# Output projection in four single tiles, and the end of a chunk begun earlier, in a bidirectional Mamba kernel

## The chip, the cores and the metric

The kernel runs on one core of one Trainium2 chip. The metric is the device time of one launch in microseconds (us). Engines: PE is the matrix engine (PEld its weight loads), DVE the vector engine, ACT the scalar engine, POOL GpSimd, SP the engine that issues most DMAs.

## The reference, cut to what matters

16,000 tokens (64 sequences of 250, after three frames are spliced into one token) get width 128. Each token row h0 is normalised to z, a forward and a backward Mamba block of inner width 256 and 16 states run over z, and two layer norms follow.

```python
h = tok(x, weight, bias)                        # (64, 250, 128): h0
z = layernorm(h)
f = mamba(z, forward weights)                   # in_proj, conv, silu, x_proj, softplus, scan, gate, out_proj
b = flip(mamba(flip(z), backward weights))
q = layernorm((f + b) * 0.5 + z) * ln_g + ln_b  # the shortcut with z, its statistics and norm
h1 = h + q
out = h1 + ffn(layernorm(h1))                   # for these shapes the ffn returns its input
# inside mamba, per channel d, state n and time t:
#   h[t] = exp(delta[t] * A) * h[t-1] + delta[t] * B[t] * x[t];   y[t] = sum_n C[t] * h[t]
```

## The kernel before, in words

**Tiling.** Two sequences (500 tokens) make a chunk; there are 32 chunks. A chunk has two phases, d = 0 forward and d = 1 backward, and a phase has 16 steps k = 0 to 15: a pair of states (r = k // 2) for one half of the 256 channels (db = k % 2). Step n of 1024 runs over one tile of 128 channels x 2 states x 500 tokens.

**One step on the engines.** ACT makes the decay `da` (two exponentials, `decay(n + 3)` at step n, so three steps ahead). PE fills the step's PSUM tile `g_ps` (`fill_g(n + 1)` at step n; it waits until scan n - 1 has freed the tile). DVE scans it (`scan(n)`, L976). POOL multiplies by C (`times_c(n - 1)` at step n, L874). PE sums the states (`add_up(n - 3)` at step n, eight matmuls with the identity). For r = 0, 1, 3, 5 the filled tile holds B alone, spread by two matmuls, and DVE multiplies by u (`times_b`, L963) ahead of the scan; for r = 2, 4, 6, 7 ACT has made the products (`make_w`, L670) and PE only turns them, with eight matmuls.

**Order.** Each engine's queue is written out by hand: in every step, the engine first does its part of the step above and then whatever a table of constants puts at that (phase, step). `CONV`, `GATES`, `XPROJ` and so on make the inputs of the next phase; the second and third constant lines of the diff place the end of a chunk. In a step PE's order is: `fill_g`, work for the next phase, transposes, output projection, tokens, `add_up`. ACT's is: `decay`, copies, `make_w`, norms.

**Two small PSUM banks.** All PE work but `g_ps` and the sums goes through two banks `m_ps`, taken in turn by a list of jobs (`all_jobs`). A job may write its bank when the job two places before it has been copied out (`bank` waits on `drained`). Before the change the jobs at the end of a forward phase are: y0, y1, turn, ut0, ut1, tail0, tail1; next come the convolutions of the following phase. In the middle of a phase they are conv0, conv1, gate0, gate1, xproj, bt, dt0, dt1, y0, y1.

**The end of a chunk c.** Its y is gated in the first half of the next chunk (steps 10 and 11 of d = 0). `out_proj(c, part)` (L450) computes two of the four tiles of 125 tokens per call with eight matmuls; ACT copies it out halved (`out_half`, L688) into `s`. In the phase d = 1 that follows, POOL adds z (`add_z`, L879), DVE takes statistics (`statistics(1, ..)`, L949), POOL makes the factors (`power`, L822 to L829), ACT normalises (`norm_q`, L694, four activations), POOL does the rest of the norm and the shortcut (`residual`, L886 to L890), DVE takes statistics again, POOL makes factors, ACT normalises (`norm_out`, L705) and SP stores.

Of the kernel before, what the change touches and what calls it, by code (L numbers as in the profile page):

```python
# [10 lines left out]
SEQS, T, DM = 64, 250, 128  # L11
# [6 lines left out]
PHASES = 2 * NCH  # L18
TP, NT = 125, 4
# [22 lines left out]
CONV, GATES, XPROJ, DT, SOFTPLUS, BT, Y0, Y1, U0, U1, UT0, UT1, PARTS, GATED0, GATED1 = 0, 4, 5, 6, 7, 6, 8, 9, 9, 10, 12, 13, 7, 10, 11  # L42
YT = (2, 3)

TURN, TAIL0, TAIL1, TOKENS = (0, 11), (0, 13), (0, 15), (1, 15)
STATS_Z, POW_Z, NORM_Z = (0, 1), (0, 3), (0, 7)
ADD_Z, STATS_Q, POW_Q, NORM_Q = (1, 6), (1, 7), (1, 8), (1, 9)
RESIDUAL, STATS_OUT, POW_OUT, NORM_OUT, STORE = (1, 10), (1, 12), (1, 13), (1, 15), (1, 15)

# [51 lines left out]
def all_jobs():  # L103


    jobs = [("tokens", 0, 0), ("turn", 0, 0)] + [j for _, j in front_jobs(0)]
    jobs += [("ut", 0, 0), ("ut", 0, 1), ("tokens", 1, 0)]
    for m in range(PHASES):
        i, d = divmod(m, 2)
        steps = front_jobs(m + 1) if m + 1 < PHASES else []  # L110
        steps += [(Y0, ("y", m - 1, 0)), (Y1, ("y", m - 1, 1))] if m > 0 else []
        steps += [(UT0, ("ut", m + 1, 0)), (UT1, ("ut", m + 1, 1))] if m + 1 < PHASES else []
        steps += [(TURN[1], ("turn", i + 1, 0))] if TURN[0] == d and i + 1 < NCH else []
        steps += [(TAIL0[1], ("tail", i - 1, 0))] if TAIL0[0] == d and i > 0 else []
        steps += [(TAIL1[1], ("tail", i - 1, 1))] if TAIL1[0] == d and i > 0 else []
        steps += [(TOKENS[1], ("tokens", i + 2, 0))] if TOKENS[0] == d and i + 2 < NCH else []
        jobs += [j for _, j in sorted(steps, key=lambda s: s[0])]
    return jobs + [("y", PHASES - 1, 0), ("y", PHASES - 1, 1), ("tail", NCH - 1, 0)]
# [17 lines left out]
def audio_tower_kernel(nc, x_t, tok_w, tok_b, dirs, ln_g, ln_b, eye, eye3, minus_eye, out):  # L136


    with ExitStack() as ctx:  # L139
# [22 lines left out]
        outw = sb("outw", [128, 2, 2, DM])  # L162
# [112 lines left out]
        def wait_drained(eng, *j):  # L275
            eng.wait_ge(drained[bank_of(*j)], drained_at(*j))
# [62 lines left out]
        def _(pe):  # L339
            def bank(*j):  # L340

                if JOB[j] >= 2:
                    pe.wait_ge(drained[bank_of(*j)], drained_at(*j) - 1)
                return m_ps[bank_of(*j)]
# [94 lines left out]
                y_skip(p, db)  # L439
                y_turn(p, db)  # L440

            def out_proj(c, part):

                for n in range(4):
                    wait_drained(pe, "y", 2 * c + n // 2, n % 2)
                m = bank("tail", c, part)
                for j in range(2):
                    at = (2 * part + j) * TP
                    for n in range(4):
                        mm = pe.matmul(m[0:TP, j * DM:(j + 1) * DM], yg[n // 2][:, n % 2, at:at + TP],  # L450
                                       outw[:, n // 2, n % 2, :], start=n == 0, stop=n == 3)
                mm.then_inc(job_filled, 1)

            def last_proj(d):

# [76 lines left out]
            for m in range(PHASES):  # L532
                i, d = divmod(m, 2)
                front = m + 1 < PHASES
                for k in range(UNITS):
                    n = UNITS * m + k
                    if 1 < n and n + 1 < TOTAL:
                        fill_g(n + 1)
                    if front:
                        if CONV <= k < CONV + 4:  # L540
                            conv(m + 1, (k - CONV) // 2, (k - CONV) % 2)
                        if k == GATES:
                            gates(m + 1, 0)
                            gates(m + 1, 1)
                        if k == XPROJ:
                            xproj(m + 1)
                        if k == BT:
                            turn_b(m + 1)
                        if k == DT:
                            dt_proj(m + 1, 0)  # L550
                            dt_proj(m + 1, 1)
                    if m > 0 and k == Y0:
                        y_back(m - 1, 0)
                    if m > 0 and k == Y1:
                        y_back(m - 1, 1)
                    if front:
                        if k == UT0:
                            turn_u(m + 1, 0)
                        if k == UT1:
                            turn_u(m + 1, 1)  # L560
                    if i + 1 < NCH and (d, k) == TURN:
                        turn(i + 1)
                    if i > 0 and (d, k) == TAIL0:
                        out_proj(i - 1, 0)
                    if i > 0 and (d, k) == TAIL1:
                        out_proj(i - 1, 1)
                    if i + 2 < NCH and (d, k) == TOKENS:
                        tokens(i + 2)
                    if n >= LAG:
                        add_up(n - LAG)  # L570
# [11 lines left out]
        def _(act):  # L582
# [173 lines left out]
            for m in range(PHASES):  # L756
                i, d = divmod(m, 2)
                front = m + 1 < PHASES
                for k in range(UNITS):
# [26 lines left out]
                            ut_copy(m + 1, 1)  # L786
                    if i + 1 < NCH and (d, k) == TURN:
                        zt_copy(i + 1)
                    if i > 0 and (d, k) == TAIL0:
                        out_half(i - 1, 0)  # L790
                    if i > 0 and (d, k) == TAIL1:
                        out_half(i - 1, 1)
                    for op in w_ops(W_ACT, m, k):
                        make_w(*op)
# [338 lines left out]
```

## Time and profile before

| what | value |
|---|---|
| three runs | 3234.64 to 3235.70 us, median 3235.68 us |
| the profiled execution | 3230.57 us, its span in the trace 3228.5 us |
| busy share of the span | DVE 93%, ACT 93%, PE 91%, POOL 91%, PEld 69% |
| mean granted clock of the matrix engine | 0.964 |

Busy shares near each other say that no engine alone is the limit all the time; which wait ends last has to be read from each stage.

### The profile page before, as it was taken

The page shows a single profiled execution, that of the slowest core. Times are in us where ns is not written, and L with a number is a line of the kernel's source. Part 1 is how long each engine was busy: PE and PEld are TensorE (multiplying, and loading weights), DVE is VectorE, ACT ScalarE, POOL GpSimd, SP SyncE. Part 2 cuts the span into 40 slices and gives each one's busy share as a digit, 9 for nine tenths or more (in the row PEclk, how much of TensorE's full clock was granted, in tenths as well). Part 3 has the DMA queues.
Part 4 walks back from the last instruction along what each step waited for, and adds up shares of the span by engine and source line. Part 5 has one row for each costly group of instructions (what it writes and reads, how often), then busy time and mean ns, then how long its engine had stood idle before and what let it go on. Part 6 is the DMA issues. An engine that isn't in the chain of part 4 may idle for free. (4 is left out here: it accounts for less than half of the span.)

```text
span 3228.5 us, 53223 instructions
## 1 busy us (share of the span) xinstructions
PE 2932.0 (91%) x18304; PEld 2233.1 (69%) x18304; DVE 3015.3 (93%) x2473; ACT 2999.4 (93%) x5626; POOL 2935.3 (91%) x1817
## 2 busy tenths in 40 slices
PE   7899999999999999999999999999999999999886
PEld 4676776776767767677677677676776776776765
DVE  5999999999999999999999999999999999999998
ACT  6999999999999999999999999999999999999995
POOL 4899999999999999999999999999999999999996
PEclk8999999999999999999999999999999999999998
DMA  3223222223222232222222222322222322222221
GB/s 90 95 78 99 92 92 92 90 86 98 93 86 91 84 99 92 92 92 82 93 92 92 92 92 78 99 92 92 92 79 97 96 95 90 87 84 99 87 88 58
DMA packets 102212, 290.52 MB, mean 90 GB/s; under 512 B 11376, under 2 KB 36155, under 8 KB 101947
## 3 DMA queue, kind: packets, MB, share of 16 engines
q1 hardware_dynamic: 101947, 287.12, 27.2%
q8 instruction: 150, 2.46, 0.3%
q14 instruction: 115, 0.94, 0.1%
HBM read 276.84 MB, written 10.24 MB: 89 GB/s over the span
## 5 line engine op out<-in xcount | busy, mean ns | idle before, releaser
L874 POOL TENSOR_TENSOR hc<-hc,c_all 128x1000 f32<-128x1000 f32 x1022 | 2343.1, 2312 | 214.3 <-DVE hc L976 213.9
L976 DVE TENSOR_TENSOR_SCAN hc<-da,g_ps 128x1000 f32<-128x1000 f32 x1024 | 2244.2, 2225 | 130.3 <-PE g_ps L348 60.3
L726 ACT ACTIVATE da<-delta,a_neg 128x498 f32<-128x498 f32 x2048 | 1331.3, 699 | 4.6 <-DVE hc L976 3.8
L348 PEld LDWEIGHTS y_ps<-ident,hc 128*125 128x125 f32 x8192 | 1049.1, 194 | 272.2 <-issue 182.4
L348 PE MATMUL y_ps<-ident,hc 128*125 128x128 f32 x8192 | 1117.6, 281 | 18.3 <-POOL hc L874 17.2
L670 ACT ACTIVATE w<-ut,bt 125x256 f32<-125x256 f32 x2048 | 891.9, 496 | 0.5 <-ACT bt L651 0.2
L348 PE MATMUL g_ps<-ident,w 125*128 125x125 f32 x4096 | 566.7, 284 | 225.3 <-DVE hc L976 214.1
L348 PEld LDWEIGHTS g_ps<-ident,w 125*128 125x128 f32 x4096 | 463.2, 146 | 272.6 <-DVE hc L976 251.4
L963 DVE TENSOR_TENSOR g_ps<-u,g_ps 128x1000 f32<-128x1000 f32 x512 | 608.4, 1188 | 39.1 <-PE g_ps L489 22.5
L381 PE MATMUL m_ps<-zt,convw 128*128 128x500 f32 x1024 | 475.8, 587 | 1.1 <-DVE a_neg L1007 1.1
L381 PEld LDWEIGHTS m_ps<-zt,convw 128*128 128x128 f32 x1024 | 189.9, 191 | 153.8 <-issue 124.1
L711 ACT ACT_TABLE_LOAD x191 | 245.1, 1283 | 3.4
L488 PE MATMUL g_ps<-dbl,pick 96*128 96x500 bf16 x512 | 199.0, 389 | 7.1 <-DVE hc L976 6.9
L489 PE MATMUL g_ps<-dbl,pick 96*128 96x500 bf16 x512 | 196.5, 384 | 0.0
L851 POOL TENSOR_TENSOR u<-delta,xc 128x500 f32<-128x500 f32 x128 | 159.2, 1244 | 0.8 <-ACT delta L643 0.8
L625 ACT ACTIVATE gate<-m_ps 128x500 f32<-128x500 f32 x128 | 75.2, 587 | 74.7 <-PE m_ps L390 74.7
L390 PE MATMUL m_ps<-zt,inw 128*128 128x500 f32 x256 | 123.0, 601 | 11.7 <-ACT xc L618 11.7
L404 PE MATMUL m_ps<-dbl,dtw 8*128 8x500 f32 x256 | 132.4, 622 | 0.1
L427 PE MATMUL m_ps<-xc,skipw 128*128 128x500 f32 x256 | 128.5, 584 | 0.0
L450 PEld LDWEIGHTS m_ps<-outw,yg 128*125 128x125 f32 x992 | 115.4, 187 | 15.1 <-ACT ut L657 10.1
L450 PE MATMUL m_ps<-outw,yg 128*125 128x128 f32 x992 | 120.5, 275 | 5.6 <-ACT ut L657 5.6
L397 PE MATMUL m_ps<-xc,xpw 128*104 128x500 f32 x256 | 117.8, 581 | 0.0
(76 smaller groups left out, 2159.5 us busy)
## 6 DMA issues: line engine op xcount, KB each, us to landing
c_all<-c_rows SPq DMA_DIRECT2D x512, 500.0 KB, 3.6
xin<-x_t SPq DMA_DIRECT2D x32, 375.0 KB, 7.5
out<-out_sb SPq DMA_DIRECT2D x31, 250.0 KB
c_rows<-dbl SPq DMA_DIRECT2D x64, 31.2 KB, 1.6
c_all<-f_conv_w SPq DMA_DIRECT2D x1, 512.0 KB
c_all<-b_conv_w SPq DMA_DIRECT2D x1, 512.0 KB
out<-out_sb SPq DMA_DIRECT2D x2, 125.0 KB
hc<-f_in_w SPq DMA_DIRECT2D x1, 128.0 KB
```

The source lines that it names most:

```text
L348: return pe.matmul(dst, src, ident[0:rows, 0:rows], start=first, stop=last, is_transpose=True, skip_group_check=True)
L381: mm = pe.matmul(columns(m), convw[d][:, k, db * 128:(db + 1) * 128], moving, start=k == 0, stop=k == TAPS - 1)
L450: mm = pe.matmul(m[0:TP, j * DM:(j + 1) * DM], yg[n // 2][:, n % 2, at:at + TP], outw[:, n // 2, n % 2, :], start=n == 0, stop=n == 3)
L488: pe.matmul(g[:, LEAD:BANK], pick[:, 2 * r, :], upper(dbl[p % 2][0:K2, :]), start=True, stop=True)
L489: pe.matmul(g[:, BANK:BANK + TC], pick[:, 2 * r + 1, :], upper(dbl[p % 2][0:K2, :]), start=True, stop=True).then_inc(b_filled, 1)
L670: op = act.activation(w[w_index(p, r) % WRING][:, e, j, :], ut[p % 2][:, j, :], ACT.Copy, scale=bt[p % 2][:, j, 2 * r + e:2 * r + e + 1])
L711: act.add_instruction(mybir.InstLoadActFuncSet(name=nc.get_next_instruction_name(), act_func_set_id=which, ins=[], outs=[]))
L726: op = act.activation(states(da[n % RING])[j].rearrange("p (s t) -> p s t", s=SC)[:, :, 1:T], steps, ACT.Exp, scale=a_neg[:, p % 2, db, 2 ...
L851: pool.tensor_tensor(u[p % 2][:, db, :], delta[p % 2][:, db, :], xc[p % 3][:, db, :], ALU.mult).then_inc(u_ready, 1)
L874: pool.tensor_tensor(hc, hc, c_all[:, pair % CRING].rearrange("p n t -> p (n t)"), ALU.mult).then_inc(hc_ready, 1)
L963: dve.tensor_tensor(g, u[p % 2][:, db, :].unsqueeze(1).broadcast_to([128, 2, TC]), g, ALU.mult).then_inc(dbx_ready, 1)
L976: dve.tensor_tensor_scan(h[n % HRING][:], da[n % RING][:], across(g_ps[n % 2]), 0.0, ALU.mult, ALU.add).then_inc(scanned, 1)
```

## The change

The output projection is issued as four single tiles at steps 12 to 15 of the forward phase (before: two tiles at step 13, two at step 15). In steps 12 and 13 the order on PE is: turn of u for half 0, tile 0, then (step 13) tile 1, turn of u for half 1; the job list becomes y0, y1, turn, ut0, tail0, ut1, tail1. ACT copies the halves at step 14 and at step 0 of the backward phase (before: 13 and 15). The work of the backward phase moves: adding z from step 6 to 1, its statistics from 7 to 2, the factors from 8 to 3, the norm on ACT from 9 to 5, the residual from 10 to 6, the second statistics from 12 to 10, their factors from 13 to 12. The last norm and the store stay at step 15. No instruction is added or dropped.

```diff
-TURN, TAIL0, TAIL1, TOKENS = (0, 11), (0, 13), (0, 15), (1, 15)
+TURN, TAIL, TOKENS = (0, 11), ((0, 12), (0, 13), (0, 14), (0, 15)), (1, 15)
+OUT0, OUT1 = (0, 14), (1, 0)
 STATS_Z, POW_Z, NORM_Z = (0, 1), (0, 3), (0, 7)
-ADD_Z, STATS_Q, POW_Q, NORM_Q = (1, 6), (1, 7), (1, 8), (1, 9)
-RESIDUAL, STATS_OUT, POW_OUT, NORM_OUT, STORE = (1, 10), (1, 12), (1, 13), (1, 15), (1, 15)
+ADD_Z, STATS_Q, POW_Q, NORM_Q = (1, 1), (1, 2), (1, 3), (1, 5)
+RESIDUAL, STATS_OUT, POW_OUT, NORM_OUT, STORE = (1, 6), (1, 10), (1, 12), (1, 15), (1, 15)
...
-        steps += [(UT0, ("ut", m + 1, 0)), (UT1, ("ut", m + 1, 1))] if m + 1 < PHASES else []
+        steps += [(UT0, ("ut", m + 1, 0))] if m + 1 < PHASES else []
         steps += [(TURN[1], ("turn", i + 1, 0))] if TURN[0] == d and i + 1 < NCH else []
-        steps += [(TAIL0[1], ("tail", i - 1, 0))] if TAIL0[0] == d and i > 0 else []
-        steps += [(TAIL1[1], ("tail", i - 1, 1))] if TAIL1[0] == d and i > 0 else []
+        steps += [(TAIL[1][1], ("tail", i - 1, 0))] if TAIL[1][0] == d and i > 0 else []
+        steps += [(UT1, ("ut", m + 1, 1))] if m + 1 < PHASES else []
+        steps += [(TAIL[3][1], ("tail", i - 1, 1))] if TAIL[3][0] == d and i > 0 else []
...
-            def out_proj(c, part):
+            def out_proj(c, tile):
+                part, j = divmod(tile, 2)
+                if tile == 0:
+                    for n in range(4):
+                        wait_drained(pe, "y", 2 * c + n // 2, n % 2)
+                m = bank("tail", c, part)
                 for n in range(4):
-                    wait_drained(pe, "y", 2 * c + n // 2, n % 2)
-                m = bank("tail", c, part)
-                for j in range(2):
-                    at = (2 * part + j) * TP
-                    for n in range(4):
-                        mm = pe.matmul(m[0:TP, j * DM:(j + 1) * DM], yg[n // 2][:, n % 2, at:at + TP],
-                                       outw[:, n // 2, n % 2, :], start=n == 0, stop=n == 3)
-                mm.then_inc(job_filled, 1)
+                    mm = pe.matmul(m[0:TP, j * DM:(j + 1) * DM], yg[n // 2][:, n % 2, tile * TP:(tile + 1) * TP],
+                                   outw[:, n // 2, n % 2, :], start=n == 0, stop=n == 3)
+                if j == 1:
+                    mm.then_inc(job_filled, 1)
...
                         if k == UT0:
                             turn_u(m + 1, 0)
+                    if i > 0 and (d, k) in TAIL:
+                        out_proj(i - 1, TAIL.index((d, k)))
+                    if front:
                         if k == UT1:
                             turn_u(m + 1, 1)
...
-                    if i > 0 and (d, k) == TAIL0:
+                    if i > 0 and (d, k) == OUT0:
                         out_half(i - 1, 0)
-                    if i > 0 and (d, k) == TAIL1:
+                    if i > 0 and (d, k) == OUT1:
                         out_half(i - 1, 1)
```

## Rows read from the trace of the kernel before

**Rows 1.** Waits over the whole span: us in total, times, longest us.

```profile
DVE hc L976 <- PE g_ps L348: 60.3, 34, 1.9
DVE stats L949 <- POOL s L890: 20.6, 30, 0.7
POOL hc L874 <- DVE hc L976: 213.9, 237, 7.2
```

**Rows 2.** Timeline, end of a forward phase: start us, us, engine, line, operation, [idle before].

```profile
1561.66 8.62 DVE L976 TENSOR_TENSOR_SCAN hc<-da,g_ps 128x1000 f32<-128x1000 f32 x4
1564.86 0.60 PE L348 MATMUL m_ps<-ident,u 128*125 128x128 f32 x4
1565.18 0.58 ACT L607 ACTIVATE zt<-m_ps 128x500 f32<-128x500 f32 x1
...
1567.65 0.59 ACT L657 ACTIVATE ut<-m_ps 125x512 f32<-125x512 f32 x1
...
1568.38 1.98 PE L450 MATMUL m_ps<-outw,yg 128*125 128x128 f32 x16 [0.20 <-ACT ut L657]
...
1570.20 1.04 PE L348 MATMUL y_ps<-ident,hc 128*125 128x128 f32 x8
1570.46 0.38 ACT L688 ACTIVATE s<-m_ps 125x256 f32<-125x256 f32 x1 [0.54 <-PE m_ps L450]
1570.74 1.30 ACT L726 ACTIVATE da<-delta,a_neg 128x498 f32<-128x498 f32 x2
1571.07 1.02 PE L348 MATMUL g_ps<-ident,w 125*128 125x125 f32 x8
...
1572.22 2.24 DVE L976 TENSOR_TENSOR_SCAN hc<-da,g_ps 128x1000 f32<-128x1000 f32 x1 [1.94 <-PE g_ps L348]
...
1573.03 0.38 PE L489 MATMUL g_ps<-dbl,pick 96*128 96x500 bf16 x1
...
1574.38 1.18 DVE L963 TENSOR_TENSOR g_ps<-u,g_ps 128x1000 f32<-128x1000 f32 x1
```

**Rows 3.** Timeline, steps 4 to 8 of the backward phase that follows.

```profile
1589.69 1.96 PE L390 MATMUL m_ps<-zt,inw 128*128 128x500 f32 x4 [0.23 <-ACT xc L618]
...
1593.07 1.21 DVE L963 TENSOR_TENSOR g_ps<-u,g_ps 128x1000 f32<-128x1000 f32 x1 [0.48 <-PE g_ps L489]
...
1594.87 0.56 ACT L636 ACTIVATE dbl<-m_ps 104x500 f32<-104x500 f32 x1
...
1596.53 0.22 ACT L651 ACTIVATE bt<-m_ps 125x64 f32<-125x64 f32 x1
...
1597.90 1.14 PE L348 MATMUL y_ps<-ident,hc 128*125 128x128 f32 x8
1598.88 1.02 PE L348 MATMUL g_ps<-ident,w 125*128 125x125 f32 x8
...
1600.03 0.84 DVE L949 BATCH_NORM_STATS2 stats<-s 125x6 f32<-125x128 f32 x4
...
1601.21 4.33 DVE L976 TENSOR_TENSOR_SCAN hc<-da,g_ps 128x1000 f32<-128x1000 f32 x2
```

**Rows 4.** Timeline, steps 9 to 13 of that backward phase.

```profile
1608.64 1.63 ACT L694 ACTIVATE s<-s,shift,rstd 125x128 f32<-125x128 f32 x4
...
1609.65 1.07 PE L348 MATMUL g_ps<-ident,w 125*128 125x125 f32 x8 [1.97 <-DVE hc L976]
...
1613.69 1.93 PE L348 MATMUL g_ps<-ident,w 125*128 125x125 f32 x8 [1.40 <-DVE hc L976]
...
1616.46 0.87 DVE L949 BATCH_NORM_STATS2 stats<-s 125x6 f32<-125x128 f32 x4 [0.69 <-POOL s L890]
```

**Rows 5.** Two stretches: us, busy of PE, PEld, DVE, ACT, POOL, granted clock, DMA.

```profile
1562.00:1576.00 14.00, 11.77 (x102) 11.04 (x101) 11.92 (x7) 13.04 (x28) 13.07 (x7) 1.00 0.33 111
1609.00:1619.00 10.00, 7.95 (x48) 7.66 (x49) 9.14 (x14) 8.67 (x18) 9.84 (x8) 0.66 0.17 53
```

**Rows 6.** Groups by line: busy us, mean ns of one, idle before.

```profile
L879 POOL TENSOR_TENSOR s<-s,z 125x512 f32<-125x512 f32 x31 | 39.6, 1279 | 0.0
```

More of the change, by code:

```diff
@@ L562, in _ @@
                         turn(i + 1)
-                    if i > 0 and (d, k) == TAIL0:
-                        out_proj(i - 1, 0)
-                    if i > 0 and (d, k) == TAIL1:
-                        out_proj(i - 1, 1)
                     if i + 2 < NCH and (d, k) == TOKENS:
@@ L788, in _ @@
                         zt_copy(i + 1)
-                    if i > 0 and (d, k) == TAIL0:
+                    if i > 0 and (d, k) == OUT0:
                         out_half(i - 1, 0)
-                    if i > 0 and (d, k) == TAIL1:
+                    if i > 0 and (d, k) == OUT1:
                         out_half(i - 1, 1)
```

## The prediction

> **What bounds the kernel now.** I read the waits first, then the timeline of one chunk. DVE is the engine to follow: its scans run back to back, and only three waits of it return in every chunk. The total of waits shows two of them, a scan that waits for PE's filling of g_ps, and statistics that wait for POOL [rows 1]. The timeline places them. At the end of the forward phase scan 15 starts at 1572.22 after 1.94 us of idling [rows 2]. In the backward phase `times_b(6)` waits 0.48 us for PE [rows 3], and the second statistics wait 0.69 us for the residual [rows 4]. That is 3.11 us a chunk. About 30 of the 32 chunks have the whole pattern, so 93 us are all that a better order of work could win on DVE. A new wait on DVE costs its full length; one on another engine costs what reaches DVE.
>
> **The end of the forward phase.** The change removes no PE work: both versions put two tiles between `fill_g(13)` and `fill_g(15)`, only their places differ. What changes is what PE waits for. By the new list of jobs, tile 0 goes into the bank of the turn of z, and tile 2 into the bank of tiles 0 and 1. I follow PE from the transposes of u at 1564.86 [rows 2].
>
> Pitches from [rows 2]: eight matmuls of a tile pair 1568.38 to 1570.20, so 0.91 a tile; `add_up` 1570.20 to 1571.07, 0.87; a fill of eight the same 0.87, although shown as 1.02; a transpose of u 0.60 less that overlap, 0.45. PE starts 0.14 after an ACT copy ends (1568.24 to 1568.38), ACT 0.10 after PE (1570.36 to 1570.46), DVE 0.13 after a fill (1572.09 to 1572.22). ACT neighbours overlap by 0.10 (1570.84 against 1570.74).
>
> - Tile 0 waits for the copy of zt, over at 1565.76: start 1565.90, about 0.6 after PE is free. Queued behind it: `add_up(9)`, then `fill_g(14)` at 1565.90 + 0.91 + 0.87 = 1567.68, done 1568.70. Scan 14 starts at 1568.83. It was due at 1568.04 (four scans in 8.62, the last 2.24 long): 0.79 late where it was on time before.
> - Tile 1 at 1568.55, transposes of u for half 1 at 1569.46, `add_up(10)` 1569.91, `fill_g(15)` 1570.78, done 1571.80. Scan 15 at 1571.93, only 0.29 earlier than the 1572.22 of before.
> - Tile 2 waits for the copy of tiles 0 and 1. In ACT's queue that copy now stands behind the copy of u (which waits for the transposes, over at 1570.06, so 1570.16) and a decay: 1570.16 + 0.49 + 1.20 + 0.38 = 1572.23, tile 2 at 1572.37. PE was free at 1571.65: 0.72 lost. Behind it are `add_up(11)` at 1573.28 and the fill for step 0 at 1574.15. That fill takes 0.60 (1571.07 to 1573.41 less 2 x 0.87), so 1574.75, and `times_b(0)` starts at 1574.88.
>
> Before, `times_b(0)` started at 1574.38. So this part **costs 0.50 us** a chunk instead of winning 1.94. Bounds: with no wait on a bank at all PE's own work still gives scan 15 at about 1571.34 and `times_b(0)` at 1573.57, a win of 0.81; with both waits half as long again, a loss of 1.2. I take 0.50, since every item of the sum is a row of this very stage.
>
> **Backward phase, steps 1 to 8.** `add_z` (1.28 us [rows 6]) at step 1 falls into time in which POOL waits for scans: 237 times, 0.9 us each [rows 1]. These are the steps in which DVE does a `times_b` of 1.18 and a scan of 2.24 for one product of POOL's; steps 0 to 3 are four such in a row, so it costs nothing. Without that cover it would be 1.28. The factors at step 3 go into the same slack.
>
> Statistics take 1.18 (1600.03 to 1601.21 [rows 3]) and now come after scan 2. They delay scans 3 to 7, and `fill_g(5)`, which waits for scan 3. PE's gates then start 1.18 later, less the 0.23 that they waited for xc and less the overlap 0.15: 1590.5. Before, `times_b(6)` started 3.38 after them; now it starts at 1593.88. It is due at 1592.59 + 1.18 = 1593.77. The wait of 0.48 shrinks to 0.11.
>
> Next is `norm_q`, put at step 5 of ACT. It takes 1.63 [rows 4], 1.54 from its start to the next start. Behind it in ACT's queue are a decay and the copy of bt. For that copy PE waits: `dt1` takes bt's bank, two jobs on. Gates to the copy of dbl took 5.18, from there to the copy of bt 1.66, its length is 0.22, from its end to `add_up` 1.15, then 0.98 to `fill_g(8)` at 1598.88 [rows 3]. So the new times are dbl 1595.68, bt 1595.68 + 1.66 + 1.54 = 1598.88, `add_up` 1600.25, `fill_g(8)` 1601.23, done 1602.25, scan 8 at 1602.38. Scan 8 is due 6.96 after `times_b(6)`, 1600.84. **A new wait of 1.54**: before, the statistics between scans 7 and 8 covered PE here. Bounds: 0 if PE gains 1.5 somewhere, 1.63 the whole norm; I take 1.54 because without the norm fill and scan would meet within 0.01.
>
> The residual (three operations like `add_z`, 3.8 us) waits on POOL for `norm_q` until about 1597.4. `times_c(6)` behind it is read by `add_up(6)` three steps later; that covers it. So the 0.69 of the second statistics goes. Scan 8 at 1602.38 instead of 1601.21 is +1.17, less 0.69: this part **costs 0.48**. Moving the second factors and leaving the store where it is costs nothing; the products of C, and through them SP's loads of c_all, become free no later than before. No DMA is added.
>
> **Steps 10 to 13.** In this stage PE idled 1.97 and 1.40 us and then ran eight matmuls in 1.93 instead of 1.02 [rows 4]; the granted clock of the stretch is 0.66 [rows 5], so it stood at 1.2 GHz for 6.8 of 10 us and at 2.4 for the rest. That cost nothing, because the second statistics and their wait (1.9 together) lay between scans 12 and 13 and gave PE time. Now the statistics stand at step 10, scans 11 to 15 follow without a break, and PE idles 1.2 longer ahead of `fill_g(13)`. At full clock PE needs 0.87 + 0.45 + 0.87 = 2.2 a step against 2.13 of a scan. At the lower level one step can be up to 2.2 late, less some 0.2 of slack. Bounds 0 (the clock stays) and 2.0; I take **0.7**, as the low stretch will cover only part of steps 12 and 13.
> The Trainium skill (TensorE: Matmul & The Clock Gate, HAM oscillation) says that gaps between bursts of matmuls throw PE back to the lower clock and asks for work that keeps it fed; by that the term of this part is above zero, and the rows agree that the clock was lower right after the 1.97 us gap.
>
> **The sum.** 0.50 + 0.48 + 0.70 = 1.68 us a chunk, 30 chunks: 50.4 us. The profiled execution took 3230.57, so 3281.0 in its terms; it lies 5.1 below the median of the three runs, so the runs should show **3286 us**, 1.6% slower.
>
> **Rivals.**
> - *The norm fits (the other side).* If ACT reaches `norm_q` 1.5 us earlier than I think, bt's bank is free when `dt1` comes, and 1.54 falls away: 0.50 - 1.06 = -0.56 a chunk, 3219 us, where the clock costs nothing, 3240 where it costs 0.7. For it: ACT's decays are made three steps ahead, so ACT has room. Against it: at step 4 ACT's own copies wait for PE's gates, which come later now, so ACT can't be early at step 5. It decides from about 0.6 us of gained time on. 0.23 in all: 0.13 faster, 0.10 the same.
> - *The forward banks are free in time.* Then that part wins 0.81 instead of costing 0.50: 0.37 a chunk, 3247. For it: ACT itself waited 0.54 for PE before its copy [rows 2], so it isn't late by its own work. Against it: the copy of zt ended at 1565.76, after PE will want the bank. 0.10.
> - *Both.* -1.9 to -1.2 a chunk, 3180 to 3200; the change does what it looks meant for. 0.07.
> - *The clock falls at the forward end too.* PE's new waits there (0.6 and 0.7) come on top of its waits for scans. The lower level for 6.8 us, as in the backward stage, does 3.4 us less work where PE is the limit: +102 us, 3388. Against it: this stretch had the full clock, 1.00, with waits of the same kind [rows 5]. 0.05. The Trainium skill (same page, A second HAM failure mode: psum-queue depth-cycling) reports such a fall for a kernel that cycles through PSUM banks; no stretch of this trace shows one for waits this short.
>
> **Chances and range.** My forecast has 0.55, and 3260 to 3318 as its own range (the clock's term from 0 to 2.0, a little cut at the top). What differs by less than 0.2%, 6.5 us, counts as no change. Slower: 0.55 + 0.10 + 0.05 = 0.70; same 0.10; faster 0.13 + 0.07 = 0.20. The range of 3212 to 3318 leaves out the case of both, the fallen forward clock and the ends of my own.
>
> **What would show it.** Right: the 1.94 at scan 15 splits into waits of 0.7 to 1.0 at scan 14, scan 15 and `times_b(0)`; PE idles before the projection for zt and for s; the residual's 0.69 is gone; scan 8 waits about 1.5 for `fill_g(8)` with `norm_q` between the copies of dbl and bt; scans 13 to 15 show waits where the clock is low. Wrong: no wait at scan 8, or scans 14 and 15 on time. My sum hangs most on ACT's order in steps 4 to 6 and on the copy ahead of tile 2.

## The result, and the profile after

The changed kernel takes 3349.62 us (median of four runs, 3348.57 to 3351.71), the kernel before 3235.16 us beside it. The ratio is **1.0355, 95% interval 1.0337 to 1.0373**: 3.5% slower, 114 us. The forecast was 3286 us with a range to 3318, so the direction was right and the size was not: somewhat more than twice the loss that was worked out (114 us for about 50).

The waits over the whole span of the changed kernel (us in total, times, longest us) answer to [rows 1]:

```profile
DVE hc L978 <- PE g_ps L350: 137.6, 108, 3.1
...
POOL hc L876 <- DMA c_all<-c_rows: 58.9, 25, 2.7
PE m_ps L406 <- ACT bt L653: 43.0, 30, 1.4
DVE g_ps L965 <- PE g_ps L492: 41.6, 62, 6.6
```

The scans wait 137.6 us for PE where they waited 60.3 [rows 1], 108 times in place of 34. The second statistics no longer wait for the residual. POOL's wait for loads of c_all and PE's wait for bt are new.

**A chunk** grows from 98.94 to 102.43 us in most cases, from scan 0 to the next forward scan 0: 551.83 to 654.26 in the trace after,

```profile
551.83 2.24 DVE L978 TENSOR_TENSOR_SCAN hc<-da,g_ps 128x1000 f32<-128x1000 f32 x1
...
654.26 2.24 DVE L978 TENSOR_TENSOR_SCAN hc<-da,g_ps 128x1000 f32<-128x1000 f32 x1
```

and for the same chunk 537.12 to 636.06 in the trace before:

```profile
537.12 2.24 DVE L976 TENSOR_TENSOR_SCAN hc<-da,g_ps 128x1000 f32<-128x1000 f32 x1
...
636.06 2.24 DVE L976 TENSOR_TENSOR_SCAN hc<-da,g_ps 128x1000 f32<-128x1000 f32 x1
```

**End of the forward phase** of that chunk, timeline after (start us, us, engine, line, operation, [idle before]); it answers to [rows 2]:

```profile
591.15 0.57 ACT L609 ACTIVATE zt<-m_ps 128x500 f32<-128x500 f32 x1
...
591.86 1.11 PE L452 MATMUL m_ps<-outw,yg 128*125 128x128 f32 x8 [0.47 <-ACT zt L609]
...
594.84 2.24 DVE L978 TENSOR_TENSOR_SCAN hc<-da,g_ps 128x1000 f32<-128x1000 f32 x1 [0.76 <-PE g_ps L350]
...
596.72 1.02 PE L350 MATMUL g_ps<-ident,w 125*128 125x125 f32 x8
...
597.75 0.37 ACT L690 ACTIVATE s<-m_ps 125x256 f32<-125x256 f32 x1
...
597.88 2.24 DVE L978 TENSOR_TENSOR_SCAN hc<-da,g_ps 128x1000 f32<-128x1000 f32 x1 [0.81 <-ACT da L728]
...
598.17 1.14 PE L452 MATMUL m_ps<-outw,yg 128*125 128x128 f32 x8 [0.43 <-ACT s L690]
...
600.73 1.21 DVE L965 TENSOR_TENSOR g_ps<-u,g_ps 128x1000 f32<-128x1000 f32 x1 [0.62 <-PE g_ps L492]
```

Tile 0 waits for the copy of zt, tile 2 for the copy of s, and the one wait of 1.94 has become 0.76, 0.81 and 0.62. The three add up to 0.25 more, and two waits more also break the overlap of neighbours (four scans take 8.62, one alone 2.24 [rows 2]): by the starts of its instructions DVE loses 0.47 there. The profile puts the 0.81 down to ACT's `da`. By the rows I read it as PE's fill for scan 15: that fill ends at 597.74, 0.14 ahead of the scan, as in [rows 2] (0.13), while ACT makes its decays three steps ahead.

**Steps 4 to 9 of the backward phase**, timeline after, against [rows 3]:

```profile
622.40 1.65 ACT L696 ACTIVATE s<-s,shift,rstd 125x128 f32<-125x128 f32 x4
...
625.15 0.20 ACT L653 ACTIVATE bt<-m_ps 125x64 f32<-125x64 f32 x1
...
625.50 1.07 PE L406 MATMUL m_ps<-dbl,dtw 8*128 8x500 f32 x2 [1.43 <-ACT bt L653]
...
627.48 1.53 PE L350 MATMUL g_ps<-ident,w 125*128 125x125 f32 x8
...
628.80 1.92 PE L350 MATMUL y_ps<-ident,hc 128*125 128x128 f32 x8
...
629.14 2.24 DVE L978 TENSOR_TENSOR_SCAN hc<-da,g_ps 128x1000 f32<-128x1000 f32 x1 [1.96 <-PE g_ps L350]
...
632.02 2.24 DVE L978 TENSOR_TENSOR_SCAN hc<-da,g_ps 128x1000 f32<-128x1000 f32 x1 [0.65 <-PE g_ps L350]
```

The norm runs ahead of the copy of bt, and PE idles 1.43 for it. But then the fill for scan 8 takes 1.53 instead of 1.02, the sums 1.92 instead of some 1.1, and scans 8 and 9 wait 1.96 + 0.65 = 2.61, not 1.54. The windows of that stretch (us, busy of PE, PEld, DVE, ACT, POOL, granted clock, DMA) show why, and the last two, of steps 11 to 13, answer to [rows 5]:

```profile
622.00:625.50 3.50, 2.07 (x14) 1.05 (x13) 3.37 (x3) 3.50 (x10) 2.19 (x3) 1.00 0.47 139
625.50:627.50 2.00, 2.00 (x11) 1.26 (x12) 1.68 (x1) 2.00 (x5) 1.92 (x2) 1.00 0.10 38
627.50:630.00 2.50, 2.50 (x16) 2.50 (x15) 0.86 (x1) 2.47 (x4) 2.50 (x2) 0.57 0.00 0
...
640.00:644.00 4.00, 0.73 (x7) 0.54 (x7) 3.87 (x4) 2.99 (x6) 4.00 (x4) 1.00 0.34 128
644.00:650.50 6.50, 6.50 (x48) 6.50 (x46) 5.66 (x3) 3.34 (x6) 6.18 (x7) 0.74 0.21 81
```

PE's clock is granted in full up to 627.5 and then stands mostly at the lower of its two levels (0.57 of the stretch's full rate; 1.2 GHz would be 0.50). The trace shows such a fall at step 7 of the backward phase in all 30 full chunks after, and in none before. Over scans 8 and 9 these chunks wait 2.5 to 3.1 us.

**Steps 11 to 14**, timeline after, against [rows 4]:

```profile
643.58 1.07 PE L350 MATMUL g_ps<-ident,w 125*128 125x125 f32 x8 [3.27 <-DVE hc L978]
...
645.20 0.60 ACT L659 ACTIVATE ut<-m_ps 125x512 f32<-125x512 f32 x1 [2.21 <-PE m_ps L350]
...
646.66 1.82 PE L350 MATMUL g_ps<-ident,w 125*128 125x125 f32 x8
...
648.62 4.40 DVE L978 TENSOR_TENSOR_SCAN hc<-da,g_ps 128x1000 f32<-128x1000 f32 x2 [0.84 <-PE g_ps L350]
...
648.96 0.60 ACT L659 ACTIVATE ut<-m_ps 125x512 f32<-125x512 f32 x1 [1.97 <-PE m_ps L350]
```

PE idles 3.27 behind the statistics, its clock falls, and scan 14 waits 0.84. ACT's copies of u wait 2.21 and 1.97 for PE's late and slow transposes.

### The profile page after: what moved, and what is told of

It reads as the page before. It is cut to its first block, busy times and chain, and to the rows that moved or that the text cites. A ratio compares the mean times of both kernels' runs of the same rounds, so it can differ in the third digit from the quotient of the medians.

```text
span 3348.4 us, 53161 instructions
## 1 busy us (share of the span) xinstructions
PE 2963.3 (89%) x18304; PEld 2279.2 (68%) x18304; DVE 3030.9 (91%) x2473; ACT 3006.0 (90%) x5626; POOL 2941.4 (88%) x1817
## 4 chain that ended last, share of the span: by engine, by line
ACT 43%; PE 24%; DVE 18%; issue 12%; DVEq 0%; ACTq 0%; POOLq 0%; POOL 0%
ACT da L728 17%; ACT w L672 10%; DVE hc L978 8%; PE g_ps L350 7%; DVE g_ps L965 7%; PE y_ps L350 6%; ACT L713 5%; PE m_ps L392 3%; PE m_ps L452 3%; PE m_ps L350 2%; DVE stats L951 2%; ACT z L602 1%; ACT out_sb L707 1%; ACT L620 1%; ACT delta L645 1%
## 5 line engine op out<-in xcount | busy, mean ns | idle before, releaser
L978 DVE TENSOR_TENSOR_SCAN hc<-da,g_ps 128x1000 f32<-128x1000 f32 x1024 | 2255.6, 2230 | 235.3 <-PE g_ps L350 137.6
L350 PEld LDWEIGHTS y_ps<-ident,hc 128*125 128x125 f32 x8192 | 1066.8, 197 | 237.0 <-issue 212.7
L350 PE MATMUL g_ps<-ident,w 125*128 125x125 f32 x4096 | 594.5, 293 | 270.4 <-DVE hc L978 266.8
L350 PEld LDWEIGHTS g_ps<-ident,w 125*128 125x128 f32 x4096 | 499.2, 153 | 312.5 <-DVE hc L978 305.9
L659 ACT ACTIVATE ut<-m_ps 125x512 f32<-125x512 f32 x128 | 75.9, 594 | 162.1 <-PE m_ps L350 162.1
L452 PE MATMUL m_ps<-outw,yg 128*125 128x128 f32 x992 | 135.2, 280 | 23.5 <-ACT s L690 13.4
```

The lines of the kernel that those rows point to most:

```text
L350: return pe.matmul(dst, src, ident[0:rows, 0:rows], start=first, stop=last, is_transpose=True, skip_group_check=True)
L978: dve.tensor_tensor_scan(h[n % HRING][:], da[n % RING][:], across(g_ps[n % 2]), 0.0, ALU.mult, ALU.add).then_inc(scanned, 1)
```

## The experiments

In each, the ratio is to the kernel before, measured beside it, with its 95% interval. "Falls at step 7" are falls of PE's granted clock that the trace of a run (one execution) shows between the starts of scans 7 and 8. Their numbers in the 32 forward and 32 backward phases are:

| | before | after | 1 | 2 | 3 | 4 | 5 | 6 | 7 | 8 | 9 | 10 | 11 | 12 |
|---|---|---|---|---|---|---|---|---|---|---|---|---|---|---|
| forward | 2 | 9 | 12 | 22 | 24 | 3 | 2 | 19 | 15 | 15 | 0 | 13 | 22 | 0 |
| backward | 0 | 30 | 17 | 28 | 4 | 29 | 27 | 10 | 28 | 11 | 5 | 8 | 9 | 0 |

**1. The tiles alone.** The changed kernel with the old constants of the backward phase.

```diff
-ADD_Z, STATS_Q, POW_Q, NORM_Q = (1, 1), (1, 2), (1, 3), (1, 5)
-RESIDUAL, STATS_OUT, POW_OUT, NORM_OUT, STORE = (1, 6), (1, 10), (1, 12), (1, 15), (1, 15)
+ADD_Z, STATS_Q, POW_Q, NORM_Q = (1, 6), (1, 7), (1, 8), (1, 9)
+RESIDUAL, STATS_OUT, POW_OUT, NORM_OUT, STORE = (1, 10), (1, 12), (1, 13), (1, 15), (1, 15)
```

> The four tiles and the new job list, with the norms where they stood before the change. Theory (the bank waits cost what the working said, 0.5 us a chunk at the forward end, and nothing else comes of it): the waits of 0.7 to 0.9 at scans 14 and 15 and of 0.6 at the first times_b of the backward phase in place of 1.94; 0.48 and 0.69 stay; 3251 us (+15), ratio 1.005. Rival (the tiles also set off the other new waits, at scans 8, 9 and 14 of the backward phase and at times_b(6) of the forward phase): 3280 us or more.

Measured 3260.89 us, ratio 1.0088 (1.0072 to 1.0105). The three waits at the forward end are there in most chunks (0.71, 0.80, 0.62). By the ratio that is a loss of 28 us where 15 were expected. What was not expected: in 12 chunks the clock falls at step 7 of the forward phase and scans 8 and 9 wait 1.1 to 1.6 us there, as in this chunk (timeline, then two windows):

```profile
664.24 2.24 DVE L978 TENSOR_TENSOR_SCAN hc<-da,g_ps 128x1000 f32<-128x1000 f32 x1 [0.50 <-PE g_ps L350]
...
667.05 2.24 DVE L978 TENSOR_TENSOR_SCAN hc<-da,g_ps 128x1000 f32<-128x1000 f32 x1 [0.57 <-PE g_ps L350]
```

```profile
660.00:663.00 3.00, 3.00 (x18) 1.79 (x16) 2.87 (x3) 2.98 (x8) 3.00 (x2) 0.96 0.23 55
663.00:666.00 3.00, 3.00 (x16) 3.00 (x15) 2.50 (x2) 2.97 (x4) 3.00 (x3) 0.50 0.34 124
```

In the backward phase the clock falls at step 7 too, 17 times, and scan 8 waits no longer for it than 0.8 us: here the first statistics still stand between scans 7 and 8 and give PE time.

**2. The backward phase alone.** The kernel before with the new constants of the two lines above.

```diff
-ADD_Z, STATS_Q, POW_Q, NORM_Q = (1, 6), (1, 7), (1, 8), (1, 9)
-RESIDUAL, STATS_OUT, POW_OUT, NORM_OUT, STORE = (1, 10), (1, 12), (1, 13), (1, 15), (1, 15)
+ADD_Z, STATS_Q, POW_Q, NORM_Q = (1, 1), (1, 2), (1, 3), (1, 5)
+RESIDUAL, STATS_OUT, POW_OUT, NORM_OUT, STORE = (1, 6), (1, 10), (1, 12), (1, 15), (1, 15)
```

> The moved norms alone, with the projection in two calls at steps 13 and 15 as before the change. Theory (all of the loss but the forward end's 0.5 a chunk comes from the norms): scan 15 of the forward phase waits 1.94 again, scans 8 and 9 of the backward phase wait 2.5 to 3.1 together, scan 14 waits 0.8 or more; 3335 us (15 less than the changed kernel), ratio 1.031. Rival (both halves of the change are needed for the large loss): under 3300 us.

Measured 3333.79 us, 1.0322 (1.0305 to 1.0339). Alone it loses 103 us, nine tenths of the whole change; the two parts' losses add up to 134, more than both together. Scan 8 waits 1.1 to 4.1 us, 2.8 in the middle, and scan 14 waits 0.4 to 0.8 in all chunks but one. One part of the expectation missed: scan 15 of the forward phase waits 0.96 in most chunks, and 1.94 only in some; I have not followed why.

**3. The norm, the residual and the second statistics back.** Only z, its statistics and factors stay early.

```diff
-ADD_Z, STATS_Q, POW_Q, NORM_Q = (1, 1), (1, 2), (1, 3), (1, 5)
-RESIDUAL, STATS_OUT, POW_OUT, NORM_OUT, STORE = (1, 6), (1, 10), (1, 12), (1, 15), (1, 15)
+ADD_Z, STATS_Q, POW_Q, NORM_Q = (1, 1), (1, 2), (1, 3), (1, 9)
+RESIDUAL, STATS_OUT, POW_OUT, NORM_OUT, STORE = (1, 10), (1, 12), (1, 13), (1, 15), (1, 15)
```

> The changed kernel, with the norm on ACT back at step 9, the residual at 10, the second statistics at 12, their factors at 13; adding z, the first statistics and factors stay early (steps 1, 2, 3). Theory (the norm ahead of the copy of bt makes the wait at scan 8, and the second statistics at step 10 that at scan 14): no wait at scans 8 and 9 beyond 0.2, PE's wait for bt gone, none at scan 14, none at times_b(6) of the following forward phase; the residual's 0.7 is back; 0.47 for the tiles less 0.4 for times_b(6) is about +0.1 a chunk: 3238 us, ratio 1.001. Rival (the early statistics make PE late by themselves): scan 8 still waits 1 us or more and the time stays over 3270.

Measured 3233.09 us, 1.0008 (0.9998 to 1.0017): no difference. In most chunks the backward phase has no wait of DVE for another engine left but the 0.62 at its start; the four with a fall at step 7 wait 0.5 to 1.7 at scan 8. The residual's 0.7, which was expected back, stays away. What is won there is lost in the forward phase: the 0.47 of the tiles, some 0.25 at `times_b(6)` in most chunks, where none was expected, and 24 falls at step 7, with about 1.1 us over scans 8 and 9.

**4 and 5. Work for PE in its wait for bt.** If the idling of 1.43 made the clock fall, work in it should keep the clock. First the same eight-row projection twice, then a matmul over all 128 rows; the result of the added one is overwritten.

```diff
+                if db == 0 and p % 2 == 0 and p > 2:
+                    pe.matmul(m[:, 0:TC], dtw[DT0:XR, p % 2, db * 128:(db + 1) * 128], dbl[p % 2][DT0:XR, :],
+                              start=True, stop=True)
```

> The changed kernel, in which PE does the first dt projection of the backward phases twice, with the same result, while it would wait 1.43 us for the copy of bt (0.9 us more matmul work, so about 0.5 of the wait stays idle). Theory (the waits at scans 8 and 9 are 2.6 to 3.1 instead of 1.54 because PE's clock falls after its own wait): the clock stays at 2.4 GHz in this stretch, scan 8 waits about 1.5 and scan 9 not at all; 1.1 to 1.5 us a chunk less, 3305 to 3315 us, ratio 1.023. Rival (the clock has no part, PE is late for another reason): the same waits or longer, 3349 us or more.

```diff
+                if db == 0 and p % 2 == 0 and p > 2:
+                    pe.matmul(m[:, 0:TC], skipw[:, p % 2, 0, :], xc[p % 3][:, 0, :], start=True, stop=True)
```

> The changed kernel, with one more matmul over all 128 rows (0.9 us; its result is overwritten by the dt projection behind it) while PE would wait for the copy of bt in the backward phases. The extra dt projection of the run before, with its eight rows, did not keep the clock up. Theory (the clock falls after this stretch because of the wait together with the eight-row matmuls around it, and the fall is what makes the waits at scans 8 and 9 longer than 1.54): the clock stays at 2.4 GHz at step 7, scan 8 waits 1.4 to 1.7 and scan 9 not; 1.1 to 1.5 us a chunk less than the changed kernel, 3305 to 3315 us. Rival (the fall doesn't depend on what PE does in the wait): scans 8 and 9 wait 2.6 to 3.1 together, 3338 to 3350 us.

Measured 3338.71 us, 1.0332 (1.0317 to 1.0347), and 3337.52 us, 1.0315 (1.0300 to 1.0331). Both miss: the clock falls at step 7 in 29 and 27 chunks and scan 8 waits 3.06. In run 5 PE is busy through the whole stretch, as these windows show, and the clock falls all the same:

```profile
620.00:622.00 2.00, 2.00 (x7) 0.74 (x6) 1.87 (x3) 2.00 (x6) 1.20 (x1) 1.00 0.73 220
622.00:624.00 2.00, 2.00 (x6) 1.09 (x6) 1.87 (x1) 2.00 (x6) 1.84 (x3) 0.77 0.16 56
```

So my first explanation, that PE's wait for bt pulls the clock down, does not hold.

**6. Run 5, and the fill of step 12 four times over** in the backward phase (the copies write the same values).

```diff
-                    for e in range(2):
-                        for j in range(NT):
-                            at = LEAD + e * TC + j * TP
-                            mm = turned(g[:, at:at + TP], src[:, e, j, db * 128:(db + 1) * 128], TP)
+                    for again in range(4 if p % 2 == 1 and k == 12 and p > 2 else 1):
+                        for e in range(2):
+                            for j in range(NT):
+                                at = LEAD + e * TC + j * TP
+                                mm = turned(g[:, at:at + TP], src[:, e, j, db * 128:(db + 1) * 128], TP)
```

> As the run with the one wide matmul, and besides PE does the eight transposes of step 12 of the backward phase four times in place of once, with the same result, in the 3.3 us that it idles at step 11. Theory (the wait at scan 14 comes from the clock that falls after this idling): the clock stays up at steps 12 and 13, scan 14 waits under 0.2, and times_b(6) of the forward phase, late because ACT's copies waited for the slow PE, has its 0.5 no more; 1.0 to 1.5 us a chunk less than with the wide matmul alone, 3265 to 3280 us. Rival (scan 14 is late because of the work of steps 12 and 13 itself): no less than with the wide matmul alone.

Measured 3282.44 us, 1.0148 (1.0133 to 1.0163), 55 us below run 5. With more work for PE the kernel gets faster: the clock stays up at steps 11 and 12, and the waits at scan 14 and at `times_b(6)` of the next forward phase are gone. The run also parts the two causes at scan 8, because the clock at step 7 of the backward phase now falls in only 10 chunks, for a reason that I have not found. In the forward phase it falls in 19 instead of 2, and scans 8 and 9 wait 1.1 to 1.7 us there: that part got worse. Timeline of two successive chunks, the first without a fall, the second with one:

```profile
518.76 1.02 PE L350 MATMUL g_ps<-ident,w 125*128 125x125 f32 x8
...
519.92 4.36 DVE L981 TENSOR_TENSOR_SCAN hc<-da,g_ps 128x1000 f32<-128x1000 f32 x2 [1.44 <-PE g_ps L350]
...
620.22 1.76 PE L350 MATMUL g_ps<-ident,w 125*128 125x125 f32 x8
...
622.11 2.24 DVE L981 TENSOR_TENSOR_SCAN hc<-da,g_ps 128x1000 f32<-128x1000 f32 x1 [3.07 <-PE g_ps L350]
```

and the windows that go with them:

```profile
517.00:519.00 2.00, 2.00 (x13) 1.26 (x13) 1.48 (x1) 2.00 (x5) 1.92 (x2) 1.00 0.11 44
...
617.00:619.00 2.00, 2.00 (x7) 0.94 (x6) 2.00 (x1) 2.00 (x7) 1.84 (x3) 0.83 0.30 110
619.00:622.00 3.00, 3.00 (x17) 3.00 (x17) 0.04 (x1) 2.97 (x5) 3.00 (x2) 0.55 0.02 5
```

With the same instructions scan 8 waits 1.44 at the full clock and 3.07 behind the fall. The norm in bt's way costs the first (run 11 moves the norm alone), the clock the other 1.63.

**7. The second statistics at step 12, their factors at 13.**

```diff
-RESIDUAL, STATS_OUT, POW_OUT, NORM_OUT, STORE = (1, 6), (1, 10), (1, 12), (1, 15), (1, 15)
+RESIDUAL, STATS_OUT, POW_OUT, NORM_OUT, STORE = (1, 6), (1, 12), (1, 13), (1, 15), (1, 15)
```

> The changed kernel, with the second statistics back at step 12 and their factors at 13; the rest as changed. Theory (the statistics at step 10 leave PE idle longer and take away the time that covered its slow stretch): scan 14 waits under 0.2 instead of 0.8 to 2.0, scans 8 and 9 still wait 2.6 to 3.1; 0.8 to 1.3 us a chunk less than the changed kernel, 3310 to 3325 us. Rival (scan 14 waits for the late chain of step 8, wherever the statistics are): 3340 us or more.

Measured 3324.17 us, 1.0277 (1.0260 to 1.0294): 25 us less than the changed kernel's 3349.6. The wait at scan 14 is gone; the statistics between scans 12 and 13 give PE the time it lacked there, although the clock still falls at step 12 in 15 chunks. It isn't a full gain, as scan 8 waits up to 4.1 us in some chunks.

**8. The first two tiles of the projection at step 11.** The kernel before with one constant changed, and the order of jobs that goes with it.

```diff
-TURN, TAIL0, TAIL1, TOKENS = (0, 11), (0, 13), (0, 15), (1, 15)
+TURN, TAIL0, TAIL1, TOKENS = (0, 11), (0, 11), (0, 15), (1, 15)
...
-        steps += [(UT0, ("ut", m + 1, 0)), (UT1, ("ut", m + 1, 1))] if m + 1 < PHASES else []
...
         steps += [(TAIL0[1], ("tail", i - 1, 0))] if TAIL0[0] == d and i > 0 else []
+        steps += [(UT0, ("ut", m + 1, 0)), (UT1, ("ut", m + 1, 1))] if m + 1 < PHASES else []
```

> The kernel before, with the first two tiles of the projection at step 11 of the forward phase, behind the turn of z, and their copy right behind that of zt; the other two stay at step 15. PE idled 1.7 us at step 11 for scan 11, which the two tiles (1.8) fill. Theory (the 1.94 at scan 15 is PE's work between the fills of steps 13 and 15, which has to leave that stretch, not to be cut finer): scan 15 waits 0 to 0.5, 1.4 to 1.9 us a chunk less than before, 3175 to 3190 us, ratio 0.983. Rival (the wait moves on, to the fill of step 13 or into a lower clock of PE): 3215 us or more.

Measured **3193.52 us, 0.9871 (0.9856 to 0.9885)**, 1.3 us a chunk less than before and 3.5 us above the theory's range. The timeline shows the tiles in PE's idle time of step 11 and no wait at scan 15:

```profile
567.15 1.91 PE L450 MATMUL m_ps<-outw,yg 128*125 128x128 f32 x16
...
567.57 6.49 DVE L976 TENSOR_TENSOR_SCAN hc<-da,g_ps 128x1000 f32<-128x1000 f32 x3
...
574.39 4.40 DVE L976 TENSOR_TENSOR_SCAN hc<-da,g_ps 128x1000 f32<-128x1000 f32 x2 [0.33 <-PE g_ps L348]
```

So most of the 1.94 [rows 2] could be won, by a place where PE has room and not by smaller pieces. The rest is in part the rival: the clock falls at step 7 of the forward phase in 15 chunks and scans 8 and 9 wait 0.9 to 1.5 us there.

**9. The dt projections over all 104 rows.** The eight rows of dbl that feed them are the last of 104. Here the matmul takes all 104, with zero weights for rows 0 to 95: as many matmuls and columns as before. As PE now reads all rows of dbl, POOL has to wait for these matmuls before it changes them; the waits show that once, at the start of the run (20.2 us, where POOL waited 18.1 for the copy of dbl), and in no chunk.

```diff
+        dt_zero = sem("dt_zero")
...
-                pe.matmul(m[:, 0:TC], dtw[DT0:XR, p % 2, db * 128:(db + 1) * 128], dbl[p % 2][DT0:XR, :],
+                pe.matmul(m[:, 0:TC], dtw[0:XR, p % 2, db * 128:(db + 1) * 128], dbl[p % 2][0:XR, :],
...
+            pe.wait_ge(dt_zero, 1)
...
+            pool.memset(dtw[0:DT0], 0.0).then_inc(dt_zero, 1)
...
+                pool.wait_ge(job_filled, filled_at("dt", p, 1))
```

> The changed kernel, with the dt projections of all phases run over all 104 rows of dbl (the weights of rows 0 to 95 are zero) where they ran over eight; same number of matmuls and columns, same result. Theory A: what lets PE's clock fall at step 7 is the stretch of matmuls on eight rows ahead of it. Then the clock stays up at step 7 in both phases, scan 8 of the backward phase waits about 1.44 us (as in the fast chunks of the run with wider and more PE work) in place of 3.06, the waits at step 8 of the forward phase are gone: about 1.6 us less in each of 30 chunks, 3300 us. Theory B: the rows don't matter, the clock falls at the same place, scan 8 waits 3.06: 3335 to 3350 us.

Measured 3293.03 us, 1.0190 (1.0173 to 1.0207): 57 us less than the changed kernel, 53 by the two ratios. The falls at step 7 go from 9 forward and 30 backward to 0 and 5. Timeline and windows of a chunk without one:

```profile
618.85 0.20 ACT L655 ACTIVATE bt<-m_ps 125x64 f32<-125x64 f32 x1
...
619.20 1.08 PE L407 MATMUL m_ps<-dbl,dtw 104*128 104x500 f32 x2 [0.89 <-ACT bt L655]
...
620.99 1.02 PE L351 MATMUL g_ps<-ident,w 125*128 125x125 f32 x8
...
622.14 4.36 DVE L982 TENSOR_TENSOR_SCAN hc<-da,g_ps 128x1000 f32<-128x1000 f32 x2 [1.24 <-PE g_ps L351]
```

```profile
618.00:620.00 2.00, 1.11 (x3) 0.49 (x3) 1.87 (x2) 2.00 (x6) 1.92 (x2) 1.00 0.66 222
620.00:622.00 2.00, 2.00 (x19) 1.89 (x18) 0.89 (x1) 1.98 (x4) 1.92 (x3) 1.00 0.03 8
```

PE idles 0.89 and is busy 1.11 of 2.00 us, less than in run 5, and keeps its clock. Scan 8 waits 1.24; in the 5 chunks with a fall it waits 2.6 to 2.9. A matmul over eight rows and one over 104 look alike in the busy time; the granted clock behind them is not the same.

**10. Run 8 with z, its statistics and factors early, the norm left at step 9.**

```diff
-ADD_Z, STATS_Q, POW_Q, NORM_Q = (1, 6), (1, 7), (1, 8), (1, 9)
+ADD_Z, STATS_Q, POW_Q, NORM_Q = (1, 1), (1, 2), (1, 3), (1, 9)
```

> The kernel before with its first two tiles at step 11 (the run that took 3193.5 us), and in the backward phase z added at step 1, statistics at step 2, factors at step 3, the norm left at step 9, the rest as in the kernel before. Theory: what hurt in the change was the norm at step 5 and the tiles behind copies, not the early statistics; these take the waits at times_b(6) (0.73) and at the second statistics (0.69) away: 97.62 - 1.42 = 96.2 us a chunk, 3193.5 - 43 = 3151 us, range 3133 to 3165. Rival: early statistics let PE's clock fall at step 7 of the forward phase in almost every chunk, as in the run with the norm moved back, and that wait of 0.7 to 1.0 eats most of it: 3170 to 3190 us.

Measured 3168.56 us, 0.9806 (0.9792 to 0.9821). Twelve chunks take 96.05 us, as the theory had it, and some others little more; twelve show what the rival named, waits of 0.9 to 1.1 us over scans 8 and 9 forward, most of them with another 1.1 to 1.6 at scan 8 backward. There are 13 falls at step 7 forward and 8 backward. The time lies between the two, just above the theory's range.

**11. The norm at step 6, behind the copy of bt.**

```diff
-ADD_Z, STATS_Q, POW_Q, NORM_Q = (1, 1), (1, 2), (1, 3), (1, 5)
-RESIDUAL, STATS_OUT, POW_OUT, NORM_OUT, STORE = (1, 6), (1, 10), (1, 12), (1, 15), (1, 15)
+ADD_Z, STATS_Q, POW_Q, NORM_Q = (1, 1), (1, 2), (1, 3), (1, 6)
+RESIDUAL, STATS_OUT, POW_OUT, NORM_OUT, STORE = (1, 7), (1, 10), (1, 12), (1, 15), (1, 15)
```

> The changed kernel with the norm one step later, at step 6 (in ACT's queue behind the copy of bt), and the residual at step 7. Theory: the wait of PE for bt (1.43) is what the norm at step 5 costs first; it is gone, and scan 8 waits 3.06 less 1.44, so about 1.6 or less: 3260 to 3305 us. Rival: the norm then delays ACT's softplus, and through it the products that PE turns for scan 8 to 10, by the same 1.5 us: the wait only changes its place, 3335 us or more.

Measured 3298.88 us, 1.0209 (1.0188 to 1.0231), 51 us below the changed kernel. The falls at step 7 of the backward phase go from 30 to 9 with it, and those of the forward phase from 9 to 22, so the norm's place moves the clock too. PE's wait for bt is gone from the waits. Part of it moved, as the rival said, but only part: PE now waits for ACT's softplus, and `times_b(10)` waits 0.66 behind it.

```profile
PE m_ps L429 <- ACT delta L645: 23.5, 21, 1.4
```

```profile
519.96 1.11 PE L429 MATMUL m_ps<-xc,skipw 128*128 128x500 f32 x2 [1.10 <-ACT delta L645]
...
522.92 1.20 DVE L965 TENSOR_TENSOR g_ps<-u,g_ps 128x1000 f32<-128x1000 f32 x1 [0.66 <-PE g_ps L492]
```

**12. Run 10 with the 104 rows of run 9.** Its edit is the diffs of runs 8, 9 and 10 together.

> The run with the half projection at step 11 and the early z and statistics (3168.6 us), with the dt projections over all 104 rows on top (weights of rows 0 to 95 zero). In that run 17 of the 30 whole chunks wait 0.9 to 1.1 us at step 8 of the forward phase or 1.1 to 1.6 at step 8 of the backward phase, behind a fall of PE's clock; the others take 96.05 us; the excess of all chunks is 26 us. Theory: the stretch on eight rows lets the clock fall there; with 104 rows nearly all of these waits go: 3140 to 3150 us. Rival: the fall there has another cause in this order of work, 3165 us or more.

Measured **3152.45 us, 0.9753 (0.9737 to 0.9769)**: 2.5% faster than the kernel before and, by the two ratios, 5.8% faster than the changed one; 2 us above the theory's range. Most of its chunks take 96.25 to 96.5 us in place of run 10's best of 96.05; I have not followed this 0.2 to 0.45. (The chunks that waited in run 10 were twelve, not the 17 that I had counted; the excess of 26 us stands.) No fall at step 7 is left in either phase, and the scans, which waited 60.3 us for PE [rows 1], wait 1.6 us for it. The group of the scans says so in its last columns (busy us, mean ns | idle before, and for how much of it which releaser):

```profile
L980 DVE TENSOR_TENSOR_SCAN hc<-da,g_ps 128x1000 f32<-128x1000 f32 x1024 | 2248.3, 2226 | 80.2 <-PE g_ps L349 1.6
```

## Where the prediction held and where it failed

By terms, in us a chunk, from the starts of DVE's instructions in the chunk at 551.83 and in the same chunk before:

| term | predicted | measured |
|---|---|---|
| end of the forward phase | 0.50 | 0.47 |
| backward phase, steps 1 to 8, with the residual's wait | 0.48 | 1.51 |
| the clock at steps 10 to 13 | 0.70 | 0.93 |
| `times_b(6)` of the next forward phase | not foreseen | 0.50 |
| sum | 1.68 | 3.41 |

The chunk is 3.49 longer in all; 30 of them make 105 of the 114 us. The rest lies in chunks in which the clock falls at step 7 of the forward phase as well, or stays low longer at step 12.

- **Forward end: right.** Both bank waits stand where they were put (0.47 and 0.43 us against 0.6 and 0.72), with the three waits of DVE behind them. Run 1 shows that this part doesn't pay; run 8 that another place for two of the tiles does.
- **Early z and statistics: right.** They cost nothing that reaches DVE, the wait at `times_b(6)` of the backward phase went, and run 3 has a backward phase almost without waits.
- **The norm ahead of the copy of bt: right in place, and in size as far as it goes.** 1.54 was predicted at scan 8; 1.44 stand there in run 6 and 1.24 in run 9 where the clock is up. Run 11 takes it away by the norm's place alone, though 0.66 of it comes back at `times_b(10)`.
- **The step that failed** is the sum for scan 8 with 1.54 as its whole price, and 1.63 as its upper bound. It took every PE duration in steps 6 to 8 at the full clock, from [rows 3], and put nothing for the clock there. But the clock falls at step 7, where the kernel before had it fall only at step 10 of this phase. Measured were 2.5 to 3.1 us over scans 8 and 9; the fall makes 1.63 of that (run 6). I asked of PE's clock at the forward end and at steps 10 to 13, and of step 7 not at all, although my own working let PE wait for bt there. The statistics between scans 7 and 8, which the change moves away, hide such a fall: in runs 1 and 8, where they stay, the clock falls there 17 and 11 times and scan 8 waits 0.3 in most chunks; in run 3, where they are moved, the four falls cost 0.5 to 1.7.
- **The clock at steps 10 to 13: right as a mechanism, a quarter too small.** The clock falls behind the idling (3.27 now, 1.97 before), and the missing statistics uncover the fall: 0.84 at scan 14 in more than half of the chunks. Two show 1.99, the upper bound that I gave. The 0.70 was picked between bounds of 0 and 2.0 and not worked out, so that it came near is in part luck. Runs 6 and 7 remove the wait in two ways, run 6 with the fall, run 7 without. The Trainium skill (TensorE: Matmul & The Clock Gate, HAM oscillation) lays such falls to gaps between bursts of matmuls. The fall behind the 3.27 is of that kind, and the traces agree: run 6 fills the gap, and the fall is gone. At step 7 they don't: the clock fell in run 5 with PE busy 2.00 of 2.00 us, and stayed up in run 9 with a gap of 0.89. There the measurement decides.
- **Not foreseen:** the 0.50 at the next `times_b(6)`. It goes with the fall at steps 11 and 12, as run 6, which removes that fall, doesn't have that wait. I read the links from the timeline and tested none alone: ACT waits about 2 us for each half of u, where it waited 0.64 and 0.69, and from there to the convolution of the next forward phase it never idles, so it stays about 1 us late. The first copy of xc starts 14.45 us after scan 0 where it was 13.50, and PE's gates and `times_b(6)` follow. A second statement missed as well: the prediction let the loads of c_all come free no later than before, and POOL waits 58.9 us for them in the whole run. In the chunk shown this wait ends at 664.77, when ACT is late already, and the scans up to scan 5 start as long after scan 0 as they did before.
- **The rivals.** "The norm fits" and "the forward banks are free in time" didn't come about. "The clock falls at the forward end too" was the right kind of mechanism at the wrong place: the clock did fall somewhere new, but at step 7.

**What stays open.** The eight-row matmuls stand ahead of step 7 in the kernel before as well, and there the clock fell at step 7 twice in 64 phases. Widening them takes most or all of the falls at step 7 away (runs 9 and 12), but what decides in which chunk it comes, and why most orders of work other than the one before bring it, in one phase or the other, these runs don't settle. One thing can be seen: in runs 4 and 5 25 chunks in a row are 102.4 us long, and the clock falls at the same step in each; where lengths vary, as in run 6, it falls in some. Which of the two follows from the other is not shown. No run changed the rows of the 16-row transposes beside them.

## What to carry to other kernels

Where work fits is read from where PE idles in the trace: four single tiles behind two bank waits cost 0.47 us a chunk, and the first two of them, whole, in an idle stretch two steps earlier than before the change win 1.3. Before an operation is put ahead of a copy on ACT, ask who waits for the copy's bank. And when a stage is costed with durations of a trace, ask whether the matrix engine's clock will still be the same there: a stretch of matmuls over few rows can look busy and still be followed by a lower clock.

## What the runs showed of the hardware that was not expected

- PE's clock fell at step 7 while its records show it busy without a gap (run 5, busy 2.00 of 2.00 us in both windows, clock 1.00 and then 0.77; run 1, busy 3.00 of 3.00 us in both, 0.96 and then 0.50). With the eight-row matmuls widened to 104 rows by zero weights the falls there went from 39 to 5 (run 9), and from 21 to none (run 12 against run 10).
- A matmul over 104 rows takes as long as one over eight: in run 9 two of them take 1.08 us, in the changed kernel 1.07.
- More work made the kernel faster: three superfluous fills more a chunk took 55 us off (run 6 against run 5), as PE kept its clock at steps 11 and 12 and lost it at step 7 of the backward phase in 10 chunks instead of 27; in the forward phase it lost it more often there, 19 times instead of 2.
